# Batch 0's pair sums on VectorE, and the weights' preparation on ScalarE, in a fused attention and slot-mixture kernel

## The diff under test

For batch 0 alone, the product of the odd rows, the pair sum and its two parts are made by VectorE; GpSimd still makes the even product. ScalarE rounds the weights of the projections, squares and scales the slot embeddings, rounds them and the first hidden weights, and centres the second ones; VectorE keeps the low parts. Some one-time steps stand at other places in the engines' programs.

```diff
+        def outer(eng, dst, k, v):            # was GpSimd's alone
+            return eng.tensor_tensor(
+                dst.rearrange("p (d h e) -> p d h e", d=HD, h=NH),
+                k.rearrange("p (o h e) -> p o h e", o=1, h=NH).broadcast_to((P, HD, NH, HD)),
+                v.rearrange("p (h d o) -> p d h o", d=HD, o=1).broadcast_to((P, HD, NH, HD)), ALU.mult)
...
 # GpSimd: sums_low, sums_high, outer_odd, pair_sum
+                if n == 0:
+                    return
...
 # GpSimd, step
-                if p is not None:
-                    slot_norms(p)
...
-                if r is not None:
-                    y_rstd_of(r)
                 if t is not None:
                     wo_order(t)
+                if r is not None:
+                    y_rstd_of(r)
...
+                if p is not None:
+                    slot_norms(p)
...
 # ScalarE
+            def slot_squares(n):
+                if n == 0:
+                    act.wait_ge(s_seload, 16)
+                    for j in range(SJ):
+                        last = act.activation(se_sq[:, j, :], se_in[:, j, :], ACT.Square, scale=1.0 / ROOT_DIM,
+                                              accum_out=se_norm[:, j:j + 1])
+                    last.then_inc(s_sesum, 1)
+            def slot_scale(n):
+                if n == 0:
+                    act.wait_ge(s_senorm, 1)
+                    for j in range(SJ):
+                        last = act.activation(se_sq[:, j, :], se_in[:, j, :], ACT.Copy, scale=se_norm[:, j:j + 1])
+                    last.then_inc(s_sescale, 1)
+            def slot_high(n):
+                if n == 0:
+                    act.wait_ge(s_w1load, 48)
+                    act.activation(gxs_col[:, :], gx_col[:, :], ACT.Copy, scale=gs_col[:, 0:1]).then_inc(s_gxs, 1)
+                    act.wait_ge(s_gxs, 1)
+                    act.wait_ge(s_seT, 1)
+                    act.activation(se_hi[:, :], LA[:, 0, :], ACT.Copy, scale=gxs_col[:, 0:1]).then_inc(s_sehi, 1)
+            def w1_high(n):
+                if n == 0:
+                    act.wait_ge(s_w1load, 48)
+                    act.activation(w1_hi[:, :], w1_in[:, :], ACT.Copy, scale=gx_col[:, 0:1]).then_inc(s_w1hi, 1)
+                    act.activation(HB[:, 1, :], w1_in[:, :], ACT.Copy, scale=gx_col[:, 0:1]).then_inc(s_w1hi, 1)
+            def w2_centre(n):
+                if n == 0:
+                    act.wait_ge(s_w2load, 16)
+                    for f in range(FJ):
+                        last = act.activation(w2_c[:, f, :], w2_in[:, f, :], ACT.Copy, scale=-1.0 / DIM,
+                                              accum_out=w2_mean[:, f:f + 1])
+                    last.then_inc(s_w2, 1)
+                    act.wait_ge(s_w2, 1)
+                    for f in range(FJ):
+                        last = act.activation(w2_c[:, f, :], w2_in[:, f, :], ACT.Identity, bias=w2_mean[:, f:f + 1])
+                    last.then_inc(s_w2, 1)
...
 # ScalarE, step (each between calls that were there before)
+                if t is not None:
+                    w2_centre(t)        # after x1_squares(l)
+                if r is not None:
+                    slot_high(r)
...
+                if t is not None:
+                    w1_high(t)          # after gelu(b, 3)
...
+                if t is not None:
+                    slot_scale(t)       # after y_squares(r)
+                if p is not None:
+                    slot_squares(p)
...
 # ScalarE, ahead of the pipeline
             act.wait_ge(s_const, 7)
+            act.wait_ge(s_wT, 1)
+            copy(wqkv_hi[:, :], LB[:, 0, 0:QKV]).then_inc(s_wqkvhi, 1)
             pipeline(act, step)
...
 # TensorE, step
-                if t is not None:
-                    slot_transpose(t)
                 if r is not None:
+                    wo_transpose(r)
                     att_transpose(r)
...
                     cumulate(t, 1)
                     cumulate(t, 2)
+                    slot_transpose(t)
                 if l is not None:
                     slots_transpose(l)
-                if t is not None:
-                    wo_transpose(t)
...
 # VectorE
-            dve.wait_ge(s_wT, 1)
-            dve.tensor_copy(wqkv_hi[:, :], LB[:, 0, 0:QKV]).then_inc(s_wu, 1)
-            dve.wait_ge(s_wu, 4)
+            dve.wait_ge(s_wqkvhi, 1)
             dve.tensor_tensor(wqkv_lo[:, :], LB[:, 0, 0:QKV], wqkv_hi[:, :].bitcast(F32), ALU.subtract)\
                 .then_inc(s_wqkv, 1)
...
-            def slot_squares(n):
-            def slot_scale(n):
-            def slot_parts(n):
-            def w1_parts(n):
-            def w2_centre(n):
...
+            def slot_low(n):
+                if n == 0:
+                    dve.wait_ge(s_sehi, 1)
+                    dve.scalar_tensor_tensor(out=se_lo[:, :], in0=LA[:, 0, :], scalar=gxs_col[:, 0:1],
+                                             in1=se_hi[:, :].bitcast(F32), op0=ALU.mult, op1=ALU.subtract)\
+                        .then_inc(s_se, 1)
+            def w1_low(n):
+                if n == 0:
+                    dve.wait_ge(s_w1hi, 2)
+                    low_part(w1_lo[:, :], HB[:, 1, :], w1_hi[:, :]).then_inc(s_w1, 1)
+            def first_sums(n, u):
+                if n == 0:
+                    loaded(dve, prev_loaded, n, 2)
+                    outer(dve, kv_prev[:, :], prev[u][:, 0:DIM], prev[u][:, DIM:2 * DIM]).then_inc(kv_odd, 1)
+                    dve.tensor_tensor(kv[:, KVF:FEAT], E[u][:, 0, DIM:2 * DIM], prev[u][:, 0:DIM], ALU.add)\
+                        .then_inc(kv_den, 1)
+                    after(dve, kv_even, n)
+                    after(dve, kv_odd, n)
+                    dve.tensor_tensor(kv[:, 0:KVF], kv[:, 0:KVF], kv_prev[:, :], ALU.add).then_inc(kv_built, 1)
+                    after(dve, kv_den, n)
+                    after(dve, kv_built, n)
+                    dve.tensor_copy(kv_hi[:, :], kv[:, :]).then_inc(kv_hi_ready, 1)
+                    after(dve, kv_hi_ready, n)
+                    low_part(kv_lo[:, :], kv[:, :], kv_hi[:, :]).then_inc(kv_lo_ready, 1)
...
 # VectorE, step
-                    wo_centre(r)
                     own_sum(r, r % 2)
...
                 if p is not None:
                     xT_low(p)
+                if r is not None:
+                    wo_centre(r)
                 if t is not None:
-                    slot_scale(t)
+                    first_sums(t, t % 2)
...
                 if r is not None:
+                    slot_low(r)
                     first_residual(r)
+                    w1_low(r)
```

More of the change, by code:

```diff
@@ L69, in attention_and_slot_mixture @@
         minus_half = sb("minus_half", [P, SJ])
-        plus_half = sb("plus_half", [P, SJ])
         w_in = sb("w_in", [P, 4, DIM])
@@ L87, in attention_and_slot_mixture @@
         se_norm = sb("se_norm", [P, SJ])
-        se_f = sb("se_f", [P, SLOTS])
+        gxs_col = sb("gxs_col", [P, 1])
         se_hi = sb("se_hi", [P, SLOTS], F32R)
@@ L167, in attention_and_slot_mixture @@
         s_w1load, s_w2load = sem("s_w1load"), sem("s_w2load")
-        s_kappa, s_seready, s_sescale, s_wqkv = (sem("s_" + n) for n in ("kappa", "seready", "sescale", "wqkv"))
+        s_kappa, s_gxs, s_sefloor, s_sehi, s_sescale, s_wqkvhi, s_wqkv, s_w1hi = (
+            sem("s_" + n) for n in ("kappa", "gxs", "sefloor", "sehi", "sescale", "wqkvhi", "wqkv", "w1hi"))
         s_wo_t, s_b_rows, s_se, s_w1, s_w2 = (sem("s_" + n) for n in ("wo_t", "b_rows", "se", "w1", "w2"))
@@ L263, in _ @@
             pool.memset(tri_f[:, :], 1.0).then_inc(s_const, 1)
-            pool.memset(plus_half[:, :], 0.5).then_inc(s_const, 1)
+            pool.memset(minus_half[:, :], -0.5).then_inc(s_const, 1)
             pool.memset(b_row[:, :], 0.0).then_inc(s_const, 1)
@@ L270, in _ @@
                                pattern=[[1, P]], channel_multiplier=-1).then_inc(s_const, 1)
-            pool.memset(minus_half[:, :], -0.5)
             pool.memset(ones_r[:, :].bitcast(F32), 1.0)
@@ L299, in slot_norms @@
                     pool.wait_ge(s_sesum, 1)
[L300 to L309, removed]
+                    pool.tensor_scalar(se_norm[:, :], se_norm[:, :], EPS_RMS ** 2 / DIM, 1.0, ALU.max, ALU.mult)\
+                        .then_inc(s_sefloor, 1)
+                    pool.wait_ge(s_sefloor, 1)
+                    pool.tensor_tensor(se_norm[:, :], se_norm[:, :], minus_half[:, 0:SJ], ALU.pow).then_inc(s_senorm, 1)
             def sums_low(n):
+                if n == 0:
+                    return
                 after(pool, kv_hi_ready, n)
@@ L349, in outer_even @@
                 after(pool, kv_lo_ready, n - 1)
-                outer(kv[:, 0:KVF], E[u][:, 0, DIM:2 * DIM], E[u][:, 0, 2 * DIM:QKV]).then_inc(kv_even, 1)
+                outer(pool, kv[:, 0:KVF], E[u][:, 0, DIM:2 * DIM], E[u][:, 0, 2 * DIM:QKV]).then_inc(kv_even, 1)
             def outer_odd(n, u):
+                if n == 0:
+                    return
                 loaded(pool, prev_loaded, n, 2)
```

(25 more changed lines are left out.)

## The program it belongs to

```python
# x: (32, 256, 128); 16 heads of 8; 8 experts of 64 slots; hidden width 512
def attention(x):                       # x is layer-normalised first
    q, k, v = exp(x @ Wq.T + bq), exp(x @ Wk.T + bk), x @ Wv.T + bv     # split in heads
    kv  = cumsum(k[:, :, :, None] * v[:, :, None, :], axis=1)           # over the sequence
    k1  = cumsum(k, axis=1)
    return (einsum('zsD,zsDd->zsd', q, kv) / sum(q * k1)) @ Wo.T + bo

def slot_mixture(x):                    # x is layer-normalised first
    xn, se = rms_norm(x, gamma_x), rms_norm(slot_embeds, gamma_slot)
    logits = einsum('bsd,etd->bset', xn, se)
    slots  = einsum('bsd,bset->betd', xn, softmax(logits, axis=1))
    y = gelu(slots @ w1) @ w2
    return einsum('bnd,bsn->bsd', y, softmax(logits over all slots))

x = x + layernorm(attention(layernorm(x)))
x = x + layernorm(slot_mixture(layernorm(x)))
```

## Where the time went without the edit

| | |
|---|---|
| median of 3 runs | 641.02 us |
| profiled execution | 639.47 us, span 637.6 us |
| TensorE matmul busy | 584.0 us (92%) |
| VectorE busy | 478.1 us (75%) |
| ScalarE busy | 444.8 us (70%) |
| GpSimd busy | 488.8 us (77%) |
| share of the chain that ended last | PE 63%, DVE 25%, ACT 5%, issue 3%, POOL 2% |

### One profiled run, no edit

The page is one execution under the profiler, slowest core; times in us unless marked ns, Lnnn a source line. Parts: engine busy times, 40 slices in busy tenths (PEclk is TensorE's granted clock), DMA queues, the critical chain, the costliest instruction groups (busy, mean ns, idle before and its releaser), DMA issues.

```text
span 637.6 us, 11570 instructions
## 1 busy us (share of the span) xinstructions
PE 584.0 (92%) x4136; PEld 516.0 (81%) x4136; DVE 478.1 (75%) x929; ACT 444.8 (70%) x1065; POOL 488.8 (77%) x501
## 2 busy tenths in 40 slices
PE   2346999999999999999999999999999999999886
PEld 1235788989888888989888888989888888988775
DVE  7877778777778878777778778777778788767621
ACT  3234777777777777777777777777777777777765
POOL 4997788888888888888888888888888888874100
PEclk9955999999999999999999999999999999999999
DMA  3000000000000000000000000000000000000000
GB/s 107 8 17 9 18 9 17 26 26 26 26 21 22 18 17 26 27 26 26 27 19 24 17 19 26 26 26 26 26 18 25 17 18 26 18 27 9 9 9 16
DMA packets 16828, 14.34 MB, mean 22 GB/s; under 512 B 2850, under 2 KB 16644, under 8 KB 16772
## 3 DMA queue, kind: packets, MB, share of 16 engines
q1 hardware_dynamic: 14708, 12.76, 6.8%
q10 hardware_dynamic: 2064, 0.86, 0.5%
HBM read 5.25 MB, written 4.19 MB: 15 GB/s over the span
## 4 chain that ended last, share of the span: by engine, by line
PE 63%; DVE 25%; ACT 5%; issue 3%; POOL 2%; DMA 1%; SPq 0%; DVEq 0%; POOLq 0%; ACTq 0%
PE HB L675 16%; DVE WB L883 13%; PE LA L656 9%; PE LA L688 8%; PE LA L635 5%; PE WB L607 3%; PE WB L533 3%; PE HB L664 2%; PE WB L608 2%; DVE att L893 2%; PE WB L558 2%; PE LB L645 2%; DVE xnT_lo L856 2%; PE WB L591 2%; ACT xnT_hi L394 2%
## 5 line engine op out<-in xcount | busy, mean ns | idle before, releaser
L675 PE MATMUL HB<-w_c,hid 128*128 128x128 f32 x1024 | 124.6, 275 | 0.7 <-ACT hid L398 0.7
L675 PEld LDWEIGHTS HB<-w_c,hid 128*128 128x128 f32 x1024 | 121.0, 192 | 1.1 <-ACT hid L398 1.1
L306 POOL TENSOR_TENSOR kv<-E 128x1024 f32<-128x1024 f32 x32 | 68.5, 2140 | 38.3 <-ACT E L394 38.2
L398 ACT ACTIVATE hid<-HB 128x512 f32<-128x512 f32 x128 | 76.5, 597 | 25.3 <-PE HB L535 22.0
L868 DVE TENSOR_TENSOR prod<-WB,E 128x768 f32<-128x768 f32 x96 | 90.5, 943 | 4.6 <-PE WB L608 4.5
L313 POOL TENSOR_TENSOR kv_lo<-kv,kv_hi 128x1152 fp32r<-128x1152 f32 x32 | 85.2, 2661 | 0.0
L883 DVE TENSOR_REDUCE WB<-prod 128x288 f32<-128x2304 f32 x32 | 82.0, 2561 | 3.2
L361 POOL TENSOR_TENSOR kv<-kv,kv_prev 128x1024 f32<-128x1024 f32 x32 | 76.6, 2393 | 0.0
L306 POOL TENSOR_TENSOR kv_prev<-prev 128x1024 f32<-128x1024 f32 x32 | 68.3, 2134 | 0.5 <-DMA prev<-E 0.4
L656 PE MATMUL LA<-xn,disp 128*128 128x129 f32 x512 | 62.5, 275 | 0.8 <-ACT disp L394 0.8
L688 PE MATMUL LA<-proc,comb 128*128 128x129 f32 x512 | 62.5, 274 | 0.7 <-ACT proc L394 0.7
(11 more groups left out here) (134 smaller groups left out, 1519.6 us busy)
## 6 DMA issues: line engine op xcount, KB each, us to landing
X<-in_L_attn_x_dram SPq DMA_DIRECT2D x32, 128.0 KB, 2.1
out_dram<-res SPq DMA_DIRECT2D x32, 128.0 KB, 1.9
prev<-E SPq DMA_DIRECT2D x32, 112.0 KB, 2.1
w_in<-in_L_ffn_w_dram ACTq DMA_DIRECT2D x2, 256.0 KB, 4.6
prev<-E SPq DMA_DIRECT2D x32, 15.0 KB, 2.0
se_in<-n_L_ffn_slot_embeds_dram ACTq DMA_DIRECT2D x1, 256.0 KB, 4.0
w_in<-in_L_attn_Wq_dram SPq DMA_DIRECT2D x1, 64.0 KB, 2.5
w_in<-in_L_attn_Wk_dram SPq DMA_DIRECT2D x1, 64.0 KB, 2.2
```

The lines of the kernel that those rows point to most:

```text
L306: return pool.tensor_tensor(dst.rearrange("p (d h e) -> p d h e", d=HD, h=NH), k.rearrange("p (o h e) -> p o h e", o=1, h=NH).broadcast_to ...
L398: act.activation(hid[:, f, :], HB[:, f % 2, :], ACT.Gelu).then_inc(gelu_ready[f], 1)
L675: last = pe.matmul(PR[:, j, :], hid[:, f, j * P:(j + 1) * P], w2_c[:, f, :], start=(f == 0), stop=(f == FJ - 1))
```

## Measured

New time over old: 0.9951, so close to no change.

The changed kernel takes 637.61 us (median of 9 runs, 636.44 to 639.42); the kernel before takes 640.33 us beside it (9 runs, 638.98 to 642.71). The ratio, taken over all runs, is 0.9951, 95% interval 0.9937 to 0.9965: about 3.1 us less. The profiled execution took 636.78 us.

A forecast was written before the change was run, and what follows sets the result against it. It took TensorE to bound the steady loop and waits through VectorE and GpSimd the first 45 us. Gains of 2.5 (pair sums), 0.8 (centring) and 0.7 us (rounding) made 4.0: 641.0 - 4.0 = 637.0 us, 634.0 to 640.5 in 8 of 10 cases.

The forecast's parts named there:

- two of its classes: Whole run: faster by over 0.5% with chance 0.57, within 0.5% with 0.36, slower by over 0.5% with 0.07.
- the loop, bound by TensorE: Steady stretch, TensorE busy 17.83 of 18 us: left alone by the change, so time saved in the first 45 us shifts the rest earlier.
- VectorE's five steps for batch 0: Start, batch 0's work moved from GpSimd: estimated at 5 us on VectorE, ending at 24.2 us instead of 26.7.
- the first product's larger gain: VectorE's first product: from 29.5 to about 25 us, not passed on whole because the third normalising hangs on GpSimd's even product.
- The centring of the output weights: Start, ahead of the attention sums: it leaves the chain of waits, saving some 0.8 us.
- The low parts of the slots and of the first hidden weights: VectorE, later in the start: these fall into its idle time; no size given.
- batch 1's normalising: VectorE, start: falls from 2.53 to about 0.8 us once GpSimd no longer makes batch 0's odd product beside it.
- ScalarE's rounding of the first weights: Start: may give 1 us, or cost as much if it brings a table load there; counted as 0.7 us gain.
- The terms for the two queues: Start, VectorE and GpSimd: batch 0's five steps end at 24.2 instead of 26.7 us, a gain of 2.5 us.
- the low part of batch 1's input: Start: ready near 19.2 us instead of 20.9, because the normalising gets shorter.
- The prediction's way to slower: TensorE's clock, half until about 63 us: one more 33 us stretch there gives near 653 us; slower by over 0.5%: 0.07.

## Looking back

### Why the prediction was right in total and where its terms were wrong

**The main cause.** The kernel is about 3 us faster because batch 0's attention begins 3.16 us earlier (34.12 us instead of 37.28) and the loop behind it is as long as before. Two queues ran side by side in the first 30 us, and VectorE's third normalising, that of batch 2, waited for the later of them: GpSimd's pair sums of batch 0 with the next even product and its root behind them, and VectorE's preparation of the weights with its first product behind it. In the kernel before the two ended together, VectorE's product at 30.38 us and GpSimd's root (`x_rs`) at 30.37:

```profile
29.44 0.94 DVE L868 TENSOR_TENSOR prod<-WB,E 128x768 f32<-128x768 f32 x1
29.65 0.72 POOL L284 TENSOR_TENSOR x_rs<-x_ve,minus_half 128x2 f32<-128x2 f32 x1
30.41 0.80 DVE L756 TENSOR_SCALAR xh<-X,x_mv,x_rs 128x128 f32<-128x128 f32 x2
```

Shortening one leaves the other. With the weights alone moved to ScalarE the kernel took 641.66 us against about 640.6 before (ratio 1.0011, no gain), and VectorE sat idle for 7.17 us ahead of its first product. With the pair sums alone moved to VectorE it took 642.20 us where they lay ahead of the scaling of the slot embeddings, and 638.97 us where they lay behind it (ratio 0.9985, interval 0.9965 to 1.0006). With both it took 637.61 us (ratio 0.9951). With the weights alone the first attention came 0.46 us later than before; but a table load, told below, delays the start of that kernel by 1.1 us, and that of the whole change by 1.16. Without it, by an estimate from these numbers, the first attention would come some 0.7 us earlier with the weights alone and 4.3 us earlier with both, while the better of the two kernels with the sums alone, which has no such load, gains 1.43 us. So the saving was read from the right stage, and it is no sum of two separate gains.

**Steps that held.** The prediction was 637.0 us, 634.0 to 640.5; 637.61 lies in it, and the gain of 0.49% lies at the border of two of its classes. It said that the loop, bound by TensorE, would pass a shift at the start through whole: from batch 3's attention to batch 31's all six kernels take 501.4 to 501.8 us. It put VectorE's five steps for batch 0 at 5 us: they took 4.8 (19.85 to 24.66). It said that the first product's larger gain would not go through, because GpSimd's next even product waits for the buffer: the product came 3.6 us earlier, the third normalising 2.4 us. The centring of the output weights, counted at 0.8 us, left the chain; its three instructions take 0.78 us. The low parts of the slots and of the first hidden weights, which it put into VectorE's idle time, lie at 42.13 and 43.31 us (0.75 and 0.68 us), where the chain of waits runs through GpSimd.

**Contention.** It said that batch 1's normalising was long because GpSimd worked beside it, and would fall from 2.53 to about 0.8 us. It fell to 0.60. With batch 0's odd product, sum and parts put back on GpSimd it took 2.52 us again, from 17.42 to 19.94, around the odd product's 17.74 to 19.86. The Trainium skill, page "SBUF — State Buffer", section "Who interferes with whom", says that VectorE and GpSimd share a pair of ports as an exclusive lock, so that, where both need it, one waits out the other's whole instruction; the trace agrees, as the normalising ends 0.08 us after the product.

**The step that failed.** It counted 0.7 us of gain for ScalarE's rounding of the first weights, though it named a table load as the risk. The load came, one more than in the kernel before (74 in the trace instead of 73), from 6.97 to 8.25 us ahead of the rounding; and the load that the pipeline asks for anyway, made at 5.17 us on an idle engine before, fell behind the rounding, 8.77 to 10.05 us. Both are in the chain. The low part of batch 0's input came at 10.48 us instead of 9.32: a loss of 1.16 us. With the rounding moved behind the pipeline's own load, the kernel took 634.98 us (4 runs, ratio to the kernel before 0.9903, against 0.9951 for the change as made), and the first attention came 2.44 us earlier. So the term was a loss against the kernel before and left 2.4 us of a possible gain unused. The Trainium skill, page "ScalarE: Activation LUTs", section "What ACT_TABLE_LOAD costs", gives about 1283 ns for a load; every load in these traces takes 1.28 us.

**Where the total owes to luck.** The terms for the two queues (2.5 us) and the centring (0.8 us) add to 3.3 us, close to the first attention's 3.16; but the 2.4 us measured at the third normalising already contain the 1.16 us lost at the start. Counted from the low part of batch 0's input, the two queues gave 3.54 us, one more than the prediction had; the kernel with the rounding moved gives the same 3.54 (4.82 at the normalising less 1.28 at the start). So the sum is 3.54 + 0.78 - 1.16 = 3.16 us: a term too small by 1.0 hid a part of one too large by 1.9. The 3.54 are 2.14 up to the low part of batch 1's input, where 1.7 was forecast, 1.06 from there to the end of the pair sums, and 0.34 behind them. Much of the excess is GpSimd, which worked beside VectorE's weights before: its small step ahead of the root (`x_ve`) took 0.51 us then and 0.19 after, for batch 1 and for batch 2, and its first even product 2.28 and 2.12. Against it stands ScalarE, whose new work behind the start the prediction gave no price: squaring slot embeddings, centring the second weights and a load kept it busy until 19.08 us, so that it rounded batch 1's input about 0.3 us after the transposes had ended (18.80).

**The clock.** The prediction's way to slower was one more long stretch of TensorE at half clock. Such stretches do move the time, but in these six profiles, one of each kernel, they do not go with one part of the change. The engine's rate is read from matmuls of 384 columns, which begin every 0.32 us at the lower level and every 0.17 us at the higher one. From batch 1's attention to batch 2's it took 17.59 us where these ran at the higher rate from 54.6 us on, 1.1 us behind batch 1's attention, and 17.92 after the change, where they had the higher rate at 53 us and the lower one again at 57.5. In the other four kernels they ran at the lower one 6.0 us behind that attention; it took 18.61 and 18.92 us where the sixteen matmuls of 129 columns that come next took 2.02 us, and 20.54 and 20.62 where these took 3.66 and 3.73. The largest and the smallest are the two kernels with the pair sums alone, which differ only in the place of the slots' scaling. So in the one profile the shift grew from 3.0 us at batch 1 to 4.0 at batch 3, and a fall of the clock near 612 us took 1.7 back at the end; the ratio of the runs, 3.1 us, lies close to the first attention's shift. What starts and ends these stretches was not tried.

### What to carry to other kernels

When one-time work is moved off an engine, find every queue that the first steady step waits for, and read off which would end last once one is shortened: half of such a move can be worth nothing. Moving an operation to ScalarE may bring a load of a table with it, as one of 1.28 us here; put it behind a load that is there anyway, and look in the chain of waits for what stands around it. Add up a forecast from the first event that moves: a loss at the start can hide in a later term that came out as forecast. In an engine with a fixed order, a one-time step that is made to wait holds up whatever stands behind it: the same five instructions on VectorE gave the first attention at 39.23 or at 35.85 us, as they lay ahead of or behind a scaling of the slot embeddings of about 1 us, for which TensorE's transposes wait, with batch 1's projection behind them.

### What the runs showed of the hardware that was not expected

TensorE's granted clock in the records does not show the level it starts from. At 35 to 40 us the kernel before is granted 0.50 and the changed one 1.00, yet the same projection runs at the same rate in both, 0.32 us from one matmul of 384 columns to the next, which for 384 columns is 1.2 GHz, the lower of the engine's two levels. First the kernel before, then the changed one, by the timeline:

```profile
39.53 0.52 PE L534 MATMUL WB<-wqkv_lo,xT_hi 128*128 128x384 f32 x1
...
39.85 0.52 PE L535 MATMUL WB<-wqkv_hi,xT_lo 128*128 128x384 f32 x1
```

```profile
36.37 0.52 PE L596 MATMUL WB<-wqkv_lo,xT_hi 128*128 128x384 f32 x1
...
36.69 0.52 PE L597 MATMUL WB<-wqkv_hi,xT_lo 128*128 128x384 f32 x1
```

So a lower mean clock in a record is no sign of a slower kernel here; the spacing of equal matmuls is.

GpSimd's smallest instructions are stretched beside VectorE too: with the pair sums alone on VectorE, behind the slots' scaling, a root of 128x2 took 1.15 us beside VectorE's low part of the slots (two operands in the same memory), against 0.70 us in the change as made, where VectorE had nothing to do.
